# Extra products of constants on TensorE, ahead of some 25 waits of a perceiver kernel

**Trace summary.** One profiled execution on the slowest core, in us unless ns is written; L12 is line 12 of the kernel. 1 busy time (PEld: TensorE's weight loads), 2 busy tenths in 40 slices (PEclk: granted clock), 3 DMA queues, 4 the chain that ended last, 5 costly groups with the idle time before them and its releaser, 6 DMA issues.

```text
span 2047.4 us, 37473 instructions
## 1 busy us (share of the span) xinstructions
PE 1884.8 (92%) x13875; PEld 1202.5 (59%) x13875; DVE 1366.1 (67%) x3210; ACT 1253.0 (61%) x2818; POOL 625.7 (31%) x737
## 2 busy tenths in 40 slices
PE   7999999998998899999999788899988799789998
PEld 4555555554575455555555457789456788555656
DVE  4776678884767577667788376654276997577382
ACT  3787778896444278777889462376264786265251
POOL 2211011112630211111110274585051565355151
PEclk9999999998998789999999898999999899899999
DMA  9677667760112857667763204153202341200110
GB/s 212 154 148 138 122 117 162 147 125 27 42 42 41 139 106 150 129 115 147 153 110 47 85 1 142 42 174 104 67 2 75 92 124 52 88 1 9 42 55 11
DMA packets 114356, 191.52 MB, mean 94 GB/s; under 512 B 17224, under 2 KB 67200, under 8 KB 107648
## 3 DMA queue, kind: packets, MB, share of 16 engines
q1 hardware_dynamic: 113184, 188.11, 41.7%
q10 hardware_dynamic: 992, 1.02, 0.2%
HBM read 135.20 MB, written 2.69 MB: 67 GB/s over the span
## 4 chain that ended last, share of the span: by engine, by line
PE 66%; DVE 22%; ACT 7%; issue 2%; DMA 1%; POOL 1%; SPq 0%; DVEq 0%; ACTq 0%; POOLq 0%
DVE WK L860 9%; PE PS L797 8%; PE PS L687 8%; PE PS L704 6%; PE PS L358 5%; PE PS L366 5%; PE PS L675 4%; PE PS L716 4%; PE PS L464 3%; PE PS L2394 2%; PE PS L491 2%; PE PS L2336 2%; PE PS L512 2%; ACT WK L563 2%; PE PS L1277 1%
## 5 line engine op out<-in xcount | busy, mean ns | idle before, releaser
L860 DVE TENSOR_REDUCE WK<-PS 128x1 f32<-128x1024 f32 x512 | 621.6, 1223 | 226.6 <-PE PS L687 172.2
L968 ACT ACTIVATE WK<-PS 128x512 f32<-128x512 f32 x840 | 464.5, 601 | 39.0 <-PE PS L687 25.0
L687 PEld LDWEIGHTS PS<-QSR,KSR 51*128 51x128 f32 x2048 | 251.4, 187 | 244.1 <-ACT WK L968 90.2
L687 PE MATMUL PS<-QSR,KSR 51*128 51x256 f32 x2048 | 379.6, 307 | 9.6 <-ACT WK L968 1.3
L675 PE MATMUL PS<-KSR,QSR 51*128 51x512 f32 x1024 | 371.5, 454 | 8.5 <-DMA QSR<-scratch_q 3.4
L797 PE MATMUL PS<-WK 128*32 128x256 f32 x2528 | 219.5, 394 | 0.6 <-ACT WK L952 0.5
L991 POOL TENSOR_TENSOR WK<-WK 128x512 fp32r<-128x512 f32 x62 | 79.3, 1278 | 442.5 <-ACT WK L929 231.9
L675 PEld LDWEIGHTS PS<-KSR,QSR 51*128 51x128 f32 x1024 | 186.3, 188 | 20.6 <-issue 12.5
L563 ACT ACTIVATE WK<-PS,WK 128x256 f32<-128x256 f32 (+1 forms) x320 | 140.6, 451 | 79.6 <-DVE WK L531 50.5
L593 POOL TENSOR_TENSOR WK<-WK 128x512 f32<-128x512 f32 x96 | 99.9, 1040 | 69.4 <-DVE WK L546 51.3
L1044 POOL TENSOR_SCALAR nbw<-WK 128x4 fp32r<-128x4 f32 x64 | 12.6, 197 | 353.1 <-DVE WK L866 345.9
(11 more groups left out here) (371 smaller groups left out, 3768.6 us busy)
## 6 DMA issues: line engine op xcount, KB each, us to landing
KSR<-WK SPq DMA_DIRECT2D x381, 128.0 KB
WB<-in_ctxT SPq DMA_DIRECT2D x78, 512.0 KB, 5.1
WK<-in_ctxT SPq DMA_DIRECT2D x40, 512.0 KB, 4.4
WK<-in_ctx SPq DMA_DIRECT2D x32, 512.0 KB, 3.9
WA<-in_ctxT SPq DMA_DIRECT2D x26, 512.0 KB, 5.2
QSR<-scratch_q SPq DMA_DIRECT2D x48, 128.0 KB, 4.2
WB<-in_L3f_qkv SPq DMA_DIRECT2D x2, 1536.0 KB, 6.2
WB<-in_L3f_w SPq DMA_DIRECT2D x2, 1536.0 KB, 9.6
```

Of the source, the lines that this page charges most:

```text
L687: return pe.e.matmul(tile["S", L, s, i][:, j * 256:j * 256 + 256], KS[s % 4][HALF[i % 2], kt * 128:(kt + 1) * 128], QS[HALF[i % 2], g % 2, ...
L860: dv.e.tensor_reduce(mt[:, n:n + 1], tile["R", L, s, n].rearrange("p a b -> p (a b)"), AX, ALU.max).then_inc(*dv.at("R", L, s, n))
L968: ac.e.activation(PR[n % NPR], tile["S", L, s, i], ACT.Exp).then_inc(*ac.at("E", L, s, i))
```

**Old kernel.**

| | before |
|---|---|
| time, median of 3 runs | 2047.43 us (2045.57 to 2051.0) |
| time of the profiled execution | 2048.77 us |
| its span, first to last instruction | 2047.4 us |
| instructions | 37473 |
| mean granted TensorE clock | 0.959 |
| TensorE products busy (PE) | 1884.8 us, 92%, 13875 instructions |
| TensorE weight loads busy (PEld) | 1202.5 us, 59% |
| VectorE busy | 1366.1 us, 67% |
| ScalarE busy | 1253.0 us, 61% |
| GpSimd busy | 625.7 us, 31% |
| chain that ended last, by engine | TensorE 66%, VectorE 22%, ScalarE 7% |

**Task.**

```python
    def _L1_xattn_ref(H, T, mask, Wq, Wk, Wv, Wo):
        ...
        scores = jnp.einsum('bhqd,bhkd->bhqk', q, k)
        ext = (1.0 - mask.astype(scores.dtype))[:, None, None, :] * jnp.finfo(scores.dtype).min
        scores = scores + ext
        attn = jax.nn.softmax(scores.astype(jnp.float32), axis=-1).astype(scores.dtype)
        out = jnp.einsum('bhqk,bhkd->bhqd', attn, v)
        out = out.transpose(0, 2, 1, 3).reshape(B, Lq, INNER)
        return out @ Wo
    ...
    x = x + _L3_attn_ref(_layernorm(x, axis=-1), L3_attn_Wqkv, L3_attn_bqkv, L3_attn_Wout, L3_attn_bout)
    x = x + _L3_ffn_ref(_layernorm(x, axis=-1), L3_ffn_wqkv, L3_ffn_q_scale, L3_ffn_k_scale, L3_ffn_wo, L3_ffn_ln_g, L3_ffn_ln_b, L3_ffn_w1, L3_ffn_b1, L3_ffn_w2, L3_ffn_b2)
    return x
```

**Patch.** A new helper `fill(b, n)` lets TensorE multiply the constants `idb` and `msk` into the PSUM bank `b`, `n` times over, each time 128 rows by 512 columns in bf16. It first waits until the bank's former content has been read and until `msk` is there. Nobody reads the result; the bank's next user overwrites it. `coming()` names the bank that the ring gives out next. Calls of `fill` stand ahead of waits in eleven of the thirteen stages, with counts from 1 to 22, about 260 products in all. No instruction of another engine is changed.

```diff
@@ -327,12 +327,26 @@
                 ac.e.preload_act_table(then)
 
-        def turn_pe(tag, src, of, *by):
+        def fill(b, n):
+
+            for event in b.owner:
+                pe.wait_ge(*event)
+            pe.wait_ge(dv, "msk")
+            for i in range(n):
+                pe.e.matmul(b.ap, idb[:, :], msk[:, 0, :], start=True, stop=True)
+
+        def coming():
+
+            return banks.banks[banks.i % len(banks.banks)]
+
+        def turn_pe(tag, src, of, *by, filled=(0, 0, 0, 0)):
 
             for f in range(2):
...
                 settle(b)
                 for t in range(NT):
+                    if f == 0 and filled[t]:
+                        fill(coming(), filled[t])
                     pe.wait_ge(*of, t)
                     pe.e.transpose(b.ap[:, t * 128:(t + 1) * 128], src[:, t, f * 128:(f + 1) * 128],
@@ -423,6 +437,7 @@
                 self.n, self.batch = 2 * nh, 2 if group == 2 else 4
                 self.causal = mask in (0, 2)
+                self.filled = {"a0": 7, "a1": 11, "a2": 4, "a3": 4}.get(tag, 3)
                 self.cols = [(0, 128 if self.causal else 256), (256, 512)]
 
@@ -449,6 +464,8 @@
             sring, tring, oring = Ring(bank[0:4]), Ring(bank[4:7]), Ring(bank[7:8])
             for k in range(pairs_ + 3):
+                if k == 2:
+                    fill(bank[7], A.filled)
                 if k < pairs_:
                     if ready is not None:
@@ -720,7 +737,7 @@
                     if L == 0:
                         pe.wait_ge(d_id)
-                    turn_pe(("xt", L), XN, (dv, ("xln", L)), dv, ac)
+                    turn_pe(("xt", L), XN, (dv, ("xln", L)), dv, ac, filled=(0, 0, 0, 6 * L))
                 elif o[0] == "QF":
                     if L == 0:
@@ -743,6 +760,10 @@
                     banks.banks, banks.i = bank, 0
                 elif o[0] == "R" and 8 * o[1] + o[2] < 12:
+                    if L:
+                        n = 8 * o[1] + o[2]
+                        if n == 0 or n > 7:
+                            fill(pairs.banks[pairs.i % 2].a, 3 if n else 12)
                     row_bank(o[1], o[2])
                     row_half(o[1], o[2], 0)
@@ -1259,6 +1280,7 @@
 
         def l0a_pe():
+            fill(bank[4], 15)
             after(pe, "l0x")
             pe.wait_ge(d_l0a)
@@ -1388,7 +1410,7 @@
             ahead[0].banks, ahead[0].i, ahead[1].banks, ahead[1].i = bank[4:8], 0, pair[2:4], 0
             xattn_pe(1, EARLY[0])
-            turn_pe("h0f", XQ, (dv, "xq0"), dv, ac)
+            turn_pe("h0f", XQ, (dv, "xq0"), dv, ac, filled=(0, 0, 0, 12))
             pe.wait_ge(dv, "h0f", 0)
             pe.wait_ge(ac, "h0f", 1)
@@ -1411,6 +1433,8 @@
                 settle(b)
                 for t in range(NT):
+                    if m == 0 and t < 2:
+                        fill(coming(), 8 - 2 * t)
                     pe.wait_ge(ac, "hq", t)
                     pe.e.transpose(b.ap.bitcast(BF)[:, t * 128:(t + 1) * 128], HQ[:, t, m * 128:(m + 1) * 128],
@@ -1587,7 +1611,7 @@
         def attn16_pe(A, W):
             tag = A.tag
-            turn_pe((tag, "h"), XN, (dv, (tag, "ln")), dv, ac)
+            turn_pe((tag, "h"), XN, (dv, (tag, "ln")), dv, ac, filled=(0, 0, 7, 3))
             pe.wait_ge(dv, (tag, "h"), 0)
             pe.wait_ge(ac, (tag, "h"), 1)
@@ -1620,6 +1644,7 @@
 
         def l1a_pe():
+            fill(coming(), 7)
             after(pe, "l1x")
             pe.wait_ge(d_l1a)
@@ -1714,8 +1739,9 @@
 
         def l1f_pe():
+            fill(coming(), 20)
             after(pe, "l1a")
-            turn_pe("h1f", XN, (dv, "ln1f"), dv, ac)
+            turn_pe("h1f", XN, (dv, "ln1f"), dv, ac, filled=(0, 0, 3, 2))
             pe.wait_ge(dv, "h1f", 0)
             pe.wait_ge(ac, "h1f", 1)
@@ -1730,6 +1756,8 @@
                 if i:
                     j = i - 1
+                    if j < 2:
+                        fill(coming(), (6, 15)[j])
                     pe.wait_ge(dv, "al", j)
                     for t in range(0, NT, 2):
@@ -1914,6 +1942,7 @@
 
         def l2x_pe():
+            fill(coming(), 22)
             after(pe, "l1f")
             for f in range(2):
@@ -1970,6 +1999,7 @@
                             i.then_inc(*pe.at("c2", n))
             end(pe, "l2x")
+            fill(ring.banks[ring.i % len(ring.banks)], 5)
 
         def l2x_dve():
@@ -2113,7 +2143,7 @@
             after(pe, "l2x")
             pe.wait_ge(d_l2a)
-            turn_pe("h2a", XR, (dv, "rms2"), dv, dv)
+            turn_pe("h2a", XR, (dv, "rms2"), dv, dv, filled=(0, 4, 1, 1))
             pe.wait_ge(dv, "h2a", 0)
             pe.wait_ge(dv, "h2a", 1)
@@ -2202,11 +2232,14 @@
             turn_pe("h2f", XN, (dv, "ln2f"), dv, ac)
             keys3_pe(2)
+            fill(coming(), 10)
             pe.wait_ge(dv, "mix", 1, 1)
             for m in range(2):
...
             for t in range(NT):
                 tokp_pe(("r2f", t), XRK[0], 2, t, WL2f["r"], 0, 256, (ac, "r2f", t))
+                if t == 0:
+                    fill(coming(), 9)
                 pe.wait_ge(dv, "ka", 1)
                 tokp_pe(("v2f", t), KA, 2, t, WL2f["v"], 0, 256, (dv, "v2f", t))
@@ -2736,6 +2770,8 @@
                 proj(("o3r", l, t), t, 0, 128, 0, (dv, "o3r", l, t)).then_inc(*pe.at("o3r", l, t))
 
+            if l == 0:
+                fill(coming(), 14)
             after(pe, "l3f0" if l else "l3a")
             pe.wait_ge(d_f1a if l else d_f0)
@@ -2780,6 +2816,7 @@
                 feat_pe(("fa", l, m), W["w1"], m * 128, HT, 2, (dv, "ag", l, m))
                 feat_pe(("fg", l, m), W["w1"], 768 + m * 128, HT, 2, (ac, "gg", l, m))
+            fill(coming(), 5)
             pe.wait_ge(dv, "ag", l, 5)
             addout_pe(("o3w", l), AG, 6, W["w2"])
```

**After the run.** The edit saved 1.7% of the run time.

| | before | after |
|---|---|---|
| time, median | 2047.43 us (2045.57 to 2051.0) | 2013.39 us (2011.96 to 2017.76) |
| ratio to before, 95% interval | | 0.983 [0.9817, 0.9842] |
| span of the profiled execution | 2047.4 us | 2010.7 us |
| mean granted TensorE clock | 0.959 | 0.991 |
| time at 0.50 in the profiled execution | 167 us | 37.5 us |

What follows compares the result with a forecast made beforehand. It took TensorE to bound most stages (92% busy, 66% of the chain of waits). Some 50 us of gains, less perhaps 6 and about 12 us, left about 32 us: 2015 us, range 1997 to 2038 us.

Steps and rivals of the forecast that it cites:

- half of TensorE's work in the low stretches on the chain: Where stages meet and the clock drops to 0.50: what can be won, estimated at some 50 us together before deductions.
- the stretch near 1600 us: Near 1600 us: claimed to be bounded by VectorE and to keep its time.
- The long stretch at the second long cross-attention: From 692 to 733 us: claimed to gain about 8 us.
- TensorE's neighbours would set the pace: From 692 to 733 us: TensorE, busy 3.10 of 4 us at half clock, would at full clock wait on its neighbours.
- Four joints: Near 491, 1172, 1228 and 1786 us: claimed to gain 4 to 6 us each.
- Nine short stretches: Nine short low-clock windows, places not given: claimed to gain 2 to 3 us each.
- gaps that still drop the clock: Gaps in TensorE's work, places not given: claimed to give back about 12 us.
- products that outlast their wait: Extra products still running when the awaited data arrive, places not given: claimed to give back perhaps 6 us.
- way to a loss: Extra products: half run past their waits at 0.45 us each, 30 to 40 us more, about 2080 us; slower chance 0.07.

**Why the prediction was right.**

**The main cause.** The change keeps TensorE's granted clock at 2.4 GHz through gaps that used to drop it to 1.2 GHz, and the work behind these gaps runs at full speed. With all 259 products in place but 2 columns wide, the kernel took 2044.0 us, 0.9994 of the kernel before as run beside it, with 160 us at 0.50. With 256 columns it took 2023.67 us (0.9895), with 75 us. With 512 columns, the change itself, it took 2013.39 us (0.983), with 37.5 us. Nothing but the columns differs between the three programs.

The Trainium skill, page "TensorE: Matmul & The Clock Gate", section "What's actually happening", says that the low clock is the default and that activity releases it. The traces agree: TensorE's first eight products in the kernel before, after 8.6 us without work, took 3.68 us, and eight of the same form took 1.94 us from 13.52 us on; and of the 167 us recorded at 0.50 later, filling gaps with unneeded work removed 130 us.

**The path.** The prediction said that half of TensorE's work in the low stretches on the chain could be won, and that the stretch near 1600 us, which it took to be bounded by VectorE, would keep its time. The times came out so. Nothing was won from 740 to 1140 us, where the clock had been full, nor around 1600 us. There the clock still drops, in one stretch of 10.2 us after as before. But the engine was misread. A window of the kernel after shows TensorE idle and both VectorE and ScalarE busy almost without a break, and the chain of waits through it is ScalarE's:

```profile
1570.00:1574.00 4.00, 0.00 (x0) 0.00 (x0) 4.00 (x54) 3.94 (x6) 0.59 (x1) 0.50 0.77 227
```

```profile
1570.99 1.16 ACT WK L2579
...
1573.22 2.06 ACT WK L2395 x8
1575.28 1.45 ACT WK L2380 x8
```

In these 10.2 us the chain has about 8 us of ScalarE (ACT), 1 us of TensorE and none of VectorE (DVE), in the trace of before too.

**The sum.** A gain of 32 us was predicted and 34.0 us were measured. The terms were less exact than the sum. By the starts of the same VectorE instructions in the traces of before and after:

- The long stretch at the second long cross-attention was taken at 8 us. In the trace it gave 8.9 us, and with its 30 products alone the kernel was 12.8 us faster by the medians (0.9945 [0.9927, 0.9964]). The prediction argued that at full clock TensorE's neighbours would set the pace. This was right in part: a round fell from 6.45 us only to 4.13 us, since 1.24 us of it are VectorE's reduction at either clock, but on the chain 2.8 us of the 4.13 us are still TensorE's.
- Four joints were taken at 4 to 6 us each, some 20 us. The one near 491 us gave 3.8 us (with a short one behind it), the one near 1172 us 3.8 us, the one near 1228 us 2.7 us. The fourth, near 1786 us, shows 4.5 us, but these can't be put down to the change: the kernel with 2-column products gained the same 4.5 us there in its execution, with 3.4 us at 0.50 in place of 13.7 us, and so did the kernel with products at the second long cross-attention alone. So 10.3 us are shown, and this term was too large.
- Nine short stretches were taken at 2 to 3 us each, some 22 us. It does not name them; of the nine other low stretches in the trace of before, outside the part from 1470 to 1750 us, six gave 2.5 to 2.9 us each, as forecast. The other three gave 0.3, -0.3 and -1.7 us, so the nine have 13.9 us together.
- From this 12 us were taken off for gaps that still drop the clock and 6 us for products that outlast their wait. The traces give gain and loss of a place together, so these two can't be read singly. 37.5 us at 0.50 remained, 10.2 of them where ScalarE holds the chain. The span shrank by 36.7 us for 129.8 us of low clock taken away, 0.28 us for each; by that ratio the other 27 us cost about 8 us, an estimate. On the chain of waits the extra products have 11.4 us, which is a bound from above, since other waits would stand there otherwise. The worst place is the one at 653 us (the -1.7 us), where the products wait for a bank that VectorE still reads. Without them this place took 1.0 to 1.1 us less.

So some 10 us too much were expected of the joints, and some 9 us too much were taken off: the three places without a gain lost about 9 us against the forecast of 2 to 3 us each, where 18 us had been set aside. The two errors met, and that the sum was met within 2 us is in part luck. The term that was mis-sized is the price of a joint: over the whole kernel each us at 0.50 that was removed gave 0.28 us, where a stretch in which TensorE alone sets the pace would give 0.50 us.

**The other side.** The prediction's way to a loss was that the products do not hold the clock and half of the 260 run past their waits at 0.45 us each. It put this at 30 to 40 us more, though 130 products at 0.45 us are 58 us. The case did not come: the products do hold the clock, and in a kernel with 14 more of them at the third cross-attention's start eight of them took 1.73 us on the chain at the full clock, 0.22 us each.

**What to carry to other kernels.**

Where the granted clock drops behind gaps of TensorE, unneeded products of constants in those gaps give back time, and what counts is that they last as long as the gap: 2 columns gave nothing, 256 columns about 60% of the gain. Put them ahead of the wait that really ends last, and into a bank that is already free; otherwise they run after the gap, on the chain, instead of in it. Price a low stretch by the rounds in it, not by half of its length: here a us at 0.50 was worth 0.28 us on average, and nothing where ScalarE held the chain of waits.

**What the runs showed of the hardware that was not expected.**

- The same instructions meet the low clock for different lengths in different executions. At 690 to 725 us the kernel after had 6.8 us at 0.50, and a kernel that is the same program up to there had 17.1 us; the gain from 690 to 740 us was 8.9 and 5.3 us. Another such pair, without 14 of the products ahead of this place, had 6.8 and 17.1 us, and 9.0 and 5.8 us. Near 1786 us the kernel before had 13.7 us, and the kernel with 2-column products and the one without any products there had 3.4 us each. One profile can therefore show several us at a joint that are not the change's. No run here shows what decides the length.
- The page "TensorE: Matmul & The Clock Gate" of the Trainium skill says, in the section "What's actually happening", that the chip's watch over activity runs freely and does not start with the kernel. The differences between these executions fit that, but no run here shows the watch itself.
- TensorE need not stand still for the clock to fall. Near 1786 us, in the kernel with 2-column products, it was busy 2.73 of 4 us ahead of the drop (0.24 us of them with such products), and its longest pause there was 1.26 us, by its trace:

```profile
1782.00:1786.00 4.00, 2.73 (x26) 1.73 (x24) 1.76 (x5) 1.93 (x8) 0.97 (x1) 1.00 0.00 0
1786.00:1790.00 4.00, 4.00 (x22) 2.93 (x22) 2.76 (x7) 2.68 (x11) 3.18 (x4) 0.57 0.00 0
```
